# Both edges of a Mamba mixer between two feed-forward calls: which norms, constants and weight loads stand inside the mixer's stage

### Which function is being tuned?

```
x = x + 0.5 * ffn(layernorm(x))      # first call
x = x + mixer(layernorm(x))          # Mamba-2 block
x = x + 0.5 * ffn(layernorm(x))      # second call, same weights

ffn(h): for blk in 0..2:             # six 1024x1024 4-bit weights with LoRA
            y = gelu(layernorm(linear(h, w[2*blk])))
            h = linear(y, w[2*blk+1]) + h
mixer(u): z, xBC, dt = split(u @ W_in)           # 2048, 2304, 32 columns
          xBC = silu(causal_conv4(xBC)); x, B, C = split(xBC)
          y = ssd(x * dt, -exp(A_log) * dt, B, C) # chunked scan, 32 heads
          y = layernorm(y * silu(z)) * norm_w + norm_b
          return y @ W_out
```

### What does the change do?

The last two norms of the first call (`ln` 6 in part, `ln` 7), the last hook and its two stores move into the mixer's stage. Eight constants are loaded during the first call, the first five projection weights at its end, and four more constants (`mrows`) in the mixer. In the mixer GpSimd copies each output chunk to `hb` in bf16 (`x2`), in place of the reload and cast; the norm of the second call's tile 0 (`ln` 8) stands among the last tile's outputs, and the loads of four weights behind the mixer's last output weights. TensorE counts up at the barrier and no longer waits there; it waits for what it needs. Buffers are laid out in another order, so that what is written early lies over what is free early. The second call's weights sit two slots further in `wbuf`.

```diff
@@ wtile
+        i = (w + 2 * call) % 4
@@ new helper
+    def ln_in(e, L, h):
+        if L < 8:
+            e.wait_ge(s["xbc"], 2 * L + h + 1)
+        else:
+            e.wait_ge(s["x2"], 8 * (L - 8) + 4 * h + 4)
@@ pe_ln
-        e.wait_ge(s["xbc"], 2 * L + 2)
+        ln_in(e, L, 1)
+        if L == 8:
+            e.wait_ge(s["expe"], 128)
+            e.wait_ge(s["ya"], 64)
@@ pe_ffn
-        pe_ln(e, call * 8)
         if call == 0:
+            pe_ln(e, 0)
...
-        if call == 0:
-            pe_ln(e, 7)
@@ pe_mixer
         e.wait_ge(s["mconst"], NMCONST)
+        e.wait_ge(s["res"], 96)
+        e.wait_ge(s["wocen"], 8)
+        e.wait_ge(s["hw"], 6)
...
         for j in range(2, 6):
             pe_proj(e, ("z", 0, j))
+        pe_ln(e, 7)
         pe_tok(e, 0)
...
                 for och in range(8):
+                    if och == 2:
+                        pe_ln(e, 8)
                     pe_out(e, t, och)
@@ dve_ffn
-            dve_ln_apply(e, 6)
-            dve_hook(e, 0, 3)
-            dve_ln_mid(e, 7)
-            dve_ln_apply(e, 7)
@@ dve_mixer
-        e.memset(ap=expa[:], constant=0.0)
-        e.wait_ge(s["mconst"], NMCONST)
...
+        e.memset(ap=expa[:], constant=0.0).then_inc(s["mset"], 1)
+        dve_ln_apply(e, 6)
+        dve_hook(e, 0, 3)
         for q in range(4):
             dve_scan(e, 0, q)
...
+            if j == 0:
+                dve_ln_mid(e, 7)
+            if 2 <= j < 4:
+                dve_ln_scale(e, 7, j - 2)
+            if 4 <= j < 6:
+                dve_ln_shift(e, 7, j - 4)
...
                 for och in range(8):
                     dve_out(e, t, och)
+                    if och == 1:
+                        dve_ln_mid(e, 8)
+                    if 3 <= och < 5:
+                        dve_ln_scale(e, 8, och - 3)
+                    if 5 <= och < 7:
+                        dve_ln_shift(e, 8, och - 5)
@@ act_mixer
-        e.wait_ge(s["mconst"], NMCONST)
-        e.activation(out=nega[:, 0:1], in_=alog_sb[:], func=AF.Exp).then_inc(s["alx"], 1)
-        e.wait_ge(s["mprep"], 1)
...
         act_conv(e, 0, 1)
+        act_ln_sq(e, 7)
...
+            if j == 0:
+                act_ln_r(e, 7)
...
+            if t == 3:
+                act_ln_sq(e, 8)
+                act_ln_r(e, 8)
@@ new helper
+    def pool_hook(e, call, i):
+        j = (8, 16)[call] + i
+        e.wait_ge(s["x1"], call * 8 + i + 1)
+        e.dma_start(out=xdram(out_t, i // 2, i % 2),
+                    in_=xhalf(j).rearrange("p (c t) -> p c t", c=4)
+                    ).then_inc(s["xst%d" % (j % 3)], 16)
@@ pool_out
         pool_store(e, t, och)
         o = t * 8 + och
+        e.wait_ge(s["projmm"], WPOS[("z", t, 15)] + 1)
+        e.tensor_copy(out=hchunk(och, t), in_=xr[:, (o % 3) * 512:(o % 3) * 512 + 512]
+                      ).then_inc(s["x2"], 1)
         if 1 <= o < 30:
             pool_xr(e, o + 2)
@@ pool_mixer
+        pool_hook(e, 0, 6)
+        pool_hook(e, 0, 7)
+        e.wait_ge(s["mset"], 1)
         pool_conv(e, 0, 0)
         pool_conv(e, 0, 1)
-        e.wait_ge(s["mprep"], 1)
@@ sp_ffn, first call
             sp_wstore(e, 6)
             sp_wstore(e, 7)
+            for u in WORDER[:NWI]:
+                sp_wi(e, u)
             e.wait_ge(s["wost0"], 64)
             e.wait_ge(s["wost1"], 64)
@@ sp_ffn, second call
-            sp_x(e, 1, 16)
-            sp_x(e, 1, 17)
-            sp_w(e, 0)
...
+            for w in range(4, 6):
                 sp_w(e, w)
@@ sp_mixer, behind the loads of the mixer's weights
+        e.wait_ge(s["projmm"], len(WORDER))
+        e.wait_ge(s["stmm"], 64)
+        e.wait_ge(s["sadd"], 64)
+        e.wait_ge(s["sbc"], 64)
+        e.wait_ge(s["csil"], 72)
+        e.wait_ge(s["sdp"], 20)
+        sp_w(e, 0)
+        sp_w(e, 1)
+        e.wait_ge(s["ydmm"], 64)
+        sp_w(e, 2)
+        sp_w(e, 3)
@@ block.tensor
             pe_ffn(e, 0)
-            stage_end(e, 1)
+            e.drain().then_inc(s["phase"], 1)
             pe_mixer(e)
-            stage_end(e, 2)
+            e.drain().then_inc(s["phase"], 1)
+            e.wait_ge(s["oadd"], 32)
             pe_ffn(e, 1)
```

More of the change, by code:

```diff
@@ L21 @@
 NWO = 5
-NMCONST = 16 * 12
+NMCONST = 16 * 8
 SEMS = ("c_small", "c_la", "c_lb", "lab", "bsp", "bmm", "bmean", "bc", "sst", "spl", "q0",
@@ L34 @@
         "sadd", "zsil", "emm", "expe", "em", "offmm", "eamm", "eac", "yo", "ydmm", "ya",
-        "yg", "ysqz", "gsum", "gsq", "gm2", "gvar", "gln", "grr", "omm", "oadd", "xlast", "xlst", "nwp",
+        "yg", "ysqz", "gsum", "gsq", "gm2", "gvar", "gln", "grr", "omm", "oadd", "mrows", "mset", "x2", "xlast", "xlst", "nwp",
         "nbs", "wof0", "wof1", "wocc", "wosc", "womm", "wocen", "wost0", "wost1", "oscl",
@@ L92, in build_program @@
     bw_sb = sb(st, "bw_sb", [128, 8])
+    idb_sb = sb(st, "idb_sb", [128, 128], BF16)
+    tri_sb = sb(st, "tri_sb", [128, 128], BF16)
+    mneg_sb = sb(st, "mneg_sb", [128, 512], BF16)
+    onesf_sb = sb(st, "onesf_sb", [128, 128])
+    i96_sb = sb(st, "i96_sb", [128, 64], BF16)
+    cbh = sb(st, "cbh", [128, 18])
+    dtb_sb = sb(st, "dtb_sb", [128, 1])
+    alog_sb = sb(st, "alog_sb", [128, 1])
+    nega = sb(st, "nega", [128, 2])
     ps = st.enter_context(nc.psum_tensor("ps", [128, 4096], F32))
@@ L97, in build_program @@
         wbuf = sb(fst, "wbuf", [128, 4 * 8 * D], BF16)
+        lsq = sb(fst, "lsq", [128, 8 * 512], BF16)
+        mu_sb = sb(fst, "mu_sb", [128, 512])
+        v_sb = sb(fst, "v_sb", [128, 512])
+        lr_sb = sb(fst, "lr_sb", [128, 512], BF16)
+        nmr_sb = sb(fst, "nmr_sb", [128, 512], BF16)
+        yv_sb = sb(fst, "yv_sb", [128, 512])
+        xh = sb(fst, "xh", [128, 3 * 4 * 512])
         ybuf = sb(fst, "ybuf", [128, 2 * 8 * 512], BF16)
         sqb = sb(fst, "sqb", [128, 8 * 512], BF16)
-        lsq = sb(fst, "lsq", [128, 8 * 512], BF16)
-        xh = sb(fst, "xh", [128, 3 * 4 * 512])
         qi = sb(fst, "qi", [128, 4 * D], I32)
@@ L107, in build_program @@
         sel_sb = sb(fst, "sel_sb", [128, 512], BF16)
[L108 to L112, removed]
         yr_sb = sb(fst, "yr_sb", [128, 512], BF16)
@@ L144, in build_program @@
     with ExitStack() as mst:
+        xdt = sb(mst, "xdt", [128, 4 * DI], BF16)
+        elhs = sb(mst, "elhs", [128, 32 * 128], BF16)
+        arhs = sb(mst, "arhs", [128, 3 * 512], BF16)
+        expa = sb(mst, "expa", [128, 3 * 512], BF16)
+        gms = sb(mst, "gms", [128, 2 * 512], BF16)
+        xdec = sb(mst, "xdec", [128, 2 * DI], BF16)
+        state = sb(mst, "state", [128, DI])
         wi = sb(mst, "wi", [128, NWI * 1024], BF16)
+        xb = sb(mst, "xb", [128, 2 * 512])
+        dtr = sb(mst, "dtr", [128, 512])
+        sbf = sb(mst, "sbf", [128, 4 * DI], BF16)
+        yb = sb(mst, "yb", [128, 16 * 512], BF16)
         wo = sb(mst, "wo", [128, NWO * 1024], BF16)
         zs = sb(mst, "zs", [128, 19 * 512], BF16)
[L148 to L152, removed]
         eb = sb(mst, "eb", [128, 2 * 1024], BF16)
+        xr = sb(mst, "xr", [128, 3 * 512])
         pre = sb(mst, "pre", [128, 3 * 516], BF16)
         cd = sb(mst, "cd", [128, 3 * 512], BF16)
-        xb = sb(mst, "xb", [128, 2 * 512])
         th = sb(mst, "th", [128, 2 * 512])
@@ L162, in build_program @@
         btm = sb(mst, "btm", [128, 512], BF16)
-        gms = sb(mst, "gms", [128, 2 * 512], BF16)
-        elhs = sb(mst, "elhs", [128, 32 * 128], BF16)
-        arhs = sb(mst, "arhs", [128, 3 * 512], BF16)
         dta = sb(mst, "dta", [128, 512])
-        dtr = sb(mst, "dtr", [128, 512])
         acum = sb(mst, "acum", [128, 512])
@@ L172, in build_program @@
         dgt = sb(mst, "dgt", [128, 2 * 256])
-        expa = sb(mst, "expa", [128, 3 * 512], BF16)
         eas = sb(mst, "eas", [128, 2 * 512], BF16)
@@ L176, in build_program @@
         yts = sb(mst, "yts", [128, 2 * 512], BF16)
-        xr = sb(mst, "xr", [128, 3 * 512])
         gvar = sb(mst, "gvar", [128, 512])
         grr = sb(mst, "grr", [128, 512])
[L180 to L188, removed]
     def loop1_units(t):
@@ L334, in yhalf, with wtile @@
         return ybuf[:, (n % 2) * 4096 + h * 2048:(n % 2) * 4096 + (h + 1) * 2048]
-    def wtile(w, dc):
-        return wbuf[:, (w % 4) * 8192 + dc * D:(w % 4) * 8192 + (dc + 1) * D]
+    def wtile(call, w, dc):
+        i = (w + 2 * call) % 4
+        return wbuf[:, i * 8192 + dc * D:i * 8192 + (dc + 1) * D]
     def xhalf(j):
@@ L345, in stores_on_slot @@
     def stores_on_slot(j):
-        base = 8 if j < 16 else 24
-        earlier = len([i for i in range(8, 16) if i % 3 == j % 3]) if base == 24 else 0
-        return earlier + len([i for i in range(base, j + 1) if i % 3 == j % 3])
+        return len([i for i in range(8, j + 1) if i % 3 == j % 3])
+    def ln_in(e, L, h):
[3 more added lines that the diff above has]
+            e.wait_ge(s["x2"], 8 * (L - 8) + 4 * h + 4)
     def pe_ln(e, L):
         t = L % 4
-        e.wait_ge(s["xbc"], 2 * L + 2)
+        ln_in(e, L, 1)
+        if L == 8:
```

(130 more changed lines are left out.)

### What did one profiled run look like?

How to read it: one execution, slowest core, us unless ns; L and a number is a source line. 1 busy time by engine, 2 the same in 40 slices (tenths; PEclk the granted TensorE clock), 3 DMA queues, 4 the chain that set the end, 5 groups by cost and what they waited for, 6 DMA issues and landing times.

```text
span 1755.6 us, 25351 instructions; the slowest of 8 cores (1743.0 to 1755.6 us)
## 1 busy us (share of the span) xinstructions
PE 1479.6 (84%) x7459; PEld 653.8 (37%) x7459; DVE 961.5 (55%) x1316; ACT 824.7 (47%) x1210; POOL 360.4 (21%) x487
## 2 busy tenths in 40 slices
PE   1577899999987647789899989989882888999998
PEld 0122334334433213334444444444331333444443
DVE  4875767585687732447535743753742254333355
ACT  1035444335454335558626853863612454545452
POOL 0100001111223115542551382145010000000000
PEclk9588999999998868899999999999995899999999
DMA  5755445776764344323363345335147131110035
GB/s 161 229 172 120 96 121 122 154 140 131 180 203 169 132 139 113 101 82 93 101 206 103 93 139 162 100 96 190 58 138 237 39 120 48 51 70 1 1 121 191
DMA packets 94298, 216.14 MB, mean 123 GB/s; under 512 B 12836, under 2 KB 22472, under 8 KB 92200
## 3 DMA queue, kind: packets, MB, share of 16 engines
q1 hardware_dynamic: 77144, 156.33, 29.6%
q0 software_dynamic: 15424, 56.40, 12.0%
q10 hardware_dynamic: 1600, 1.80, 0.5%
HBM read 183.66 MB, written 53.87 MB: 135 GB/s over the span
## 4 chain that ended last, share of the span: by engine, by line
PE 68%; DVE 10%; issue 8%; DMA 8%; ACT 3%; POOL 2%; SPq 1%; DVEq 1%; ACTq 0%; POOLq 0%
PE ps L447 32%; PE ps L524 13%; PE ps L675 5%; PE ps L535 3%; PE ps L403 2%; PE ps L645 2%; PE ps L359 1%; PE ps L596 1%; PE ps L597 1%; DMA xh<-xin 1%; PE ps L365 1%; DMA wi<-winb 1%; PE ps L379 1%; DMA xh<-out 1%; DMA ybuf<-lbr 1%
## 5 line engine op out<-in xcount | busy, mean ns | idle before, releaser
L447 PE MATMUL ps<-hb,wbuf 128*128 128x512 bf16 x1536 | 370.3, 401 | 54.6 <-DVE hb L780 35.9
L447 PE MATMUL ps<-ybuf,wbuf 128*128 128x512 bf16 x1536 | 347.8, 384 | 18.7 <-DVE hb L893 10.0
L524 PE MATMUL ps<-hb,wi 128*128 128x512 bf16 x1120 | 270.3, 390 | 34.2 <-DMA wi<-winb 23.4
L447 PEld LDWEIGHTS ps<-hb,wbuf 128*128 128x128 bf16 x1536 | 152.7, 102 | 266.3 <-issue 111.9
L447 PEld LDWEIGHTS ps<-ybuf,wbuf 128*128 128x128 bf16 x1536 | 150.7, 99 | 207.4 <-issue 34.9
L1249 ACT ACTIVATE ybuf<-ps,bc_sb 128x512 bf16<-128x512 f32 x192 | 128.5, 683 | 189.2 <-PE ps L447 189.2
L893 DVE SCALAR_TENSOR_TENSOR hb<-ps,bc_sb,hb 128x512 bf16<-128x512 f32 x192 | 140.8, 746 | 110.8 <-PE ps L447 110.3
L524 PEld LDWEIGHTS ps<-hb,wi 128*128 128x128 bf16 x1120 | 110.0, 100 | 172.9 <-issue 54.0
L1266 ACT ACTIVATE ybuf<-ybuf,lnb_sb,lnw_sb 128x512 bf16<-128x512 bf16 x192 | 137.9, 800 | 0.3
L878 DVE TENSOR_TENSOR sqb<-ybuf 128x2048 bf16<-128x2048 bf16 x48 | 60.4, 1277 | 138.4 <-ACT ybuf L1249 138.4
L675 PE MATMUL ps<-yb,wo 128*128 128x512 bf16 x512 | 114.6, 379 | 0.0
(11 more groups left out here) (169 smaller groups left out, 2088.0 us busy)
## 6 DMA issues: line engine op xcount, KB each, us to landing
wi<-winb SPq DMA_DIRECT2D x140, 256.0 KB, 2.9
qi<-wqt SPq DMA_DIRECT2D x48, 512.0 KB, 8.8
xh<-xin SPq DMA_DIRECT2D x16, 1024.0 KB, 10.5
wo<-woutb SPq DMA_DIRECT2D x64, 256.0 KB, 4.1
xh<-out SPq DMA_DIRECT2D x16, 1024.0 KB, 8.6
out<-xh POOLq DMA_DIRECT2D x14, 1024.0 KB, 5.7
wdq<-wbuf POOLq DMA_DIRECT2D x48, 256.0 KB, 6.6
wbuf<-wdq SPq DMA_DIRECT2D x48, 256.0 KB, 7.3
```

The costliest lines, as they stand in the source:

```text
L447: mm = e.matmul(out=bank(G % 3), lhsT=wtile(w, dc)[:, och * 128:och * 128 + 128], rhs=hchunk(dc, t) if which == 1 else ychunk(n, dc), star ...
L524: mm = e.matmul(out=ubank(u), lhsT=wslot(u)[:, dc * 128:(dc + 1) * 128], rhs=hchunk(dc, t), start=dc == 0, stop=dc == 7)
```

### How fast was the old version?

| | |
|---|---|
| time, median of 3 | 1756.91 us (1756.32 to 1759.55) |
| profiled execution: time, span of its slowest core | 1757.17 us, 1755.6 us |
| spans of the eight cores | 1743.0 to 1755.6 us |
| granted TensorE clock, mean by core | 0.929 to 0.936 |
| PE busy | 1479.6 us (84%) |
| DVE, ACT, POOL busy | 961.5 (55%), 824.7 (47%), 360.4 us (21%) |
| chain that ended last | PE 68%, DVE 10%, issue 8%, DMA 8%, ACT 3%, POOL 2% |

### Faster or slower?

Faster: a run takes 1.4% less time than it did.

The changed kernel takes 1733.02 us (median of 4) against 1756.62 us: a ratio of 0.9861 (95% interval 0.9842 to 0.9880), 24 us where 53 were forecast. The profiled execution took 1732.04 us; its slowest core is core 3 (span 1730.5 us).

A forecast was written before the change was run, and what follows sets the result against it. TensorE was taken to bound the kernel, idle at both mixer edges. 1756.9 less 22 (first edge), 31 (second edge) and 2 (faster clock), plus 2 (GpSimd's copies), gave 1704 us, range 1690 to 1722.

The forecast's parts named there:

- second edge: From the mixer's last outputs to the second call's first matmuls: these start at about 1323 instead of 1354.13, saving 31 us.
- first edge: From the first call's last matmuls to the mixer's projections and convolutions: TensorE's idle time there shrinks, saving 22 us.
- the two terms, 25 less 3: Entering the mixer: convolutions start 25 us earlier, less 3 us for tile 3's norm in ScalarE's and VectorE's prologue work.
- The feared slowdown: In the mixer: GpSimd's copies delay TensorE in all four tiles, norm and weight loads stretch last outputs; near 1765 us, slower 0.02.

### Why was the prediction wrong?

**The main cause.** The second call's first matmuls were moved forward, but the engines that empty TensorE's banks were not. At the second edge 31 us were forecast and 8.6 came. TensorE no longer waited at the barrier and began at 1313.7 us on core 3, 24 matmuls filled three PSUM banks, and it then stood still for 12.3 us: ScalarE was let out of the barrier only at 1329.1, squared a tile for the next norm (3.6 us) and started on the first bank at 1332.7. The barrier's last engine was GpSimd: its last 256 KB store took 8.7 us to land beside the weight loads (2.3 us before the change) and its drain took 6.1 more. With three of four weight loads moved behind the barrier and GpSimd taken out of it, the kernel took 1715.1 us instead of 1732.0, and the stretch from the last tile's first output matmul to ScalarE's start on the first bank shrank by 28.5 us against the kernel before (71.3 to 42.8), where 31 were forecast.

**The step that failed.** The forecast took the start of TensorE's matmuls (about 1323 us) as the start of the second call. The matmuls did start, on the median core, 34 us sooner behind the last sum (0.4 instead of 34.3 us). But the moment that sets the end is ScalarE's start on the first bank, since from there to the end the median core takes 393.5 to 396.7 us in every kernel, and this stayed behind a barrier that the diff leaves in place for ScalarE, VectorE, GpSimd and SyncE: from TensorE's first matmul to that moment it was 18.0 us instead of 5.0. These 13.0 us are the largest part of the 22.4 that are missing from the forecast; 7.3 are the longer last outputs of the next paragraph, beyond the 5 allowed for them, and 2.1 are that the gap taken away was 33.9 us on the median core and 36.0 on the slowest one, which the forecast read. GpSimd's drain of 6.11 us stood in the trace before, in the very chain that the sum was read from.

**The term that was mis-sized.** The forecast allowed about 5 us for the norm's 3.5 us on TensorE and for weight loads competing with the output ring. The last tile's outputs, from the first matmul to the last sum, took 44.3 us instead of 32.0. With one weight load instead of four in that stretch it was 39.7 us, so three weights cost 4.6. With the second edge put back as before it was 32.2. The norm's matmuls stand in TensorE's 31.2 us for these outputs (27.8 before), about the forecast 3.5. If these count in full, some 4 us remain, of one weight, 0.62 us copies and the norm's pieces on VectorE; they were not separated.

**The clock.** The forecast counted 2 us for a faster clock in the second call's first matmuls once TensorE would not stand idle before them. That did not come. The first 40 took 11.2 us before, at a mean granted clock of 0.78 of full speed. In the change TensorE stood idle for 13.15 us before the first 24, waiting for the last sum, and for 12.3 us behind them; the 24 took 7.5 us at 0.70 and the next 16 took 6.1 us at 0.58. With three weight loads behind the barrier and GpSimd out of it the 40 took 11.1 us at 0.79.

**What held.** The first edge was forecast at 22 us and gave 20.0: projections started 6.4 us behind the first call's last matmul instead of 38.0, and convolutions 22.4 instead of 49.1, held by GpSimd behind the hook's stores as forecast. Some 7 us of that were lost again before the first state update, where 3 were allowed for the norm of tile 3, which was moved into this stretch; that the norm costs them is not shown. So the two terms, 25 less 3, were each too small (26.7 less 6.7 were measured), and in part it is chance that the sum is near. With this edge alone the kernel took 1737.4 us (ratio 0.9889). That the 32 copies would cost 2 us was not told apart from noise: the stretch from the first state update to the last tile's outputs grew by 3.3 us with them and by 2.6 with the second edge put back, without them.

**Alone and together.** Neither cure showed its full size in the time of the slowest core. With one weight among the outputs alone the kernel took 1730.8 us, and with GpSimd out of the barrier alone 1727.5; the median core gained about 10 us in each (1715.9 and 1715.6 against 1725.4) and 19 with both (1706.0). With one weight alone, two cores lost the gain later at a lower granted clock, told in the last section. Why those two is open.

**Slower instead.** The feared slowdown, GpSimd's copies between state updates holding TensorE in all four tiles (1765 us), did not come: the stretch from the first state update to the last tile's outputs grew by 3.3 us.

### What carries over to other kernels?

Moving TensorE alone past a barrier gained here only the three PSUM banks that it could fill (7.5 us of matmuls); ask which engine must empty the first one, and read what that engine still waits for, drains included. Measure an early start by the first result taken away, not by the first matmul. Bulk prefetches placed over a ring of small loads and stores lengthened the ring here (three weights cost 4.6 us, and with GpSimd out of the barrier it was SyncE, issuing weight loads, that held ScalarE there), so put there only what the next stage needs at once.

### What did the runs show of the hardware?

In these runs transfers from different queues slowed each other. GpSimd's 256 KB ring transfers took 2.3 us (stores) and 3.6 to 4.0 us (loads) on core 5 of the kernel before once the mixer's output weights were in, and 3.8 to 6.0 us while those were loaded. On core 3 of the changed kernel they took 7.4 to 8.8 us beside the loads of the second call's four weights. With one weight loaded, on core 5, they took 2.3 to 3.1 us once it was in. The Trainium skill, "DMA: Bandwidth & Descriptors", section "Issuing engines are not separate DMA queues", says that transfers started by the scalar, sync or gpsimd engine run on the same 16 engines and interleave; these traces agree in that GpSimd's transfers lengthened beside SyncE's.

GpSimd's drain at the second barrier took 6.10 to 6.12 us behind its last landed store on every core of the four kernels in which it stands there, while VectorE's ended within 0.1 us of VectorE's last operation (core 5 of the kernel before). At other places GpSimd's drain took 9.0 us (first barrier, kernel before) and 13.4 to 14.6 us (first barrier, the five others); what sets its length is open.

With one weight among the outputs, cores 4 and 5 were granted a mean clock of 0.76 to 0.87 in stretches of 40 us from 1340 to 1500 us, while cores 6 and 7 of the same die had 0.91 to 1.00. From 1460 to 1500 TensorE was busy for all 40.00 us on cores 5 and 6, and did 154 and 187 matmuls. In the other two executions counted, too, two cores (0 and 1, then 4 and 5) had the lowest mean clocks, 0.927 to 0.929; in the last of them they were the slowest cores as well. With both edits no core's mean clock in the four executions was under 0.937.
